# Mamba block and mixture of experts: tokens gathered by an on-chip inverse permutation and turned on TensorE

### Which function is being tuned?

```python
# x: (4, 512, 512); ctx: (4, 512, 256)
def ssm(ctx, z):                         # 4 sequences of 512 steps, 512 channels, 16 states
    u = silu(conv4(in_proj @ ctx) + conv_b)
    dt, B, C = split(x_proj @ u)         # 16, 16, 16 rows
    delta = softplus(dt_proj @ dt + dt_b)
    state = state * exp(delta * A) + (delta * u) * B     # a scan over the 512 steps
    return (sum_n(state * C) + D * u) * silu(z)
x = x + ssm(ctx, layernorm(x))

xt = layernorm(x).reshape(2048, 512)     # tokens
cw = combine_weights(xt @ gate_w.T)      # best 2 of 4 groups, then best 4 of 16 experts, weights add to 1
for e in range(16):                      # up: 704 x 512, down: 512 x 352
    out += cw[:, e:e+1] * (swiglu(xt @ up[e].T) @ down[e].T)
out += swiglu(xt @ shared_up.T) @ shared_down.T          # inner width 704: two experts of 352
x = x + out
```

### Which lines change?

- No `slots_dram` is filled and scattered to, and no padding rows are stored to it. VectorE instead builds one-hot tensors of each slot's tile and line (during shared blocks 4 to 10), and TensorE multiplies them in 64 matmuls of 395 columns into `pr`; the product holds, for each slot, its token and its weight (in three bfloat16 parts).
- GpSimd gathers the 128 rows of each routed tile straight from `rows_dram` into `xg` (one indirect DMA per tile), two blocks ahead, ahead of the adds of the block before the current one. Shared rows come by a plain DMA, once for both shared experts.
- TensorE turns each tile by 8 float16 transposes into PSUM, ahead of the up-projection, and ScalarE copies it to `xT`. The transposing DMAs are gone.
- In the scan, GpSimd and not VectorE writes the low half of the rows of the first three sequences; the two small copies beside it are gone.
- In the prologue the moments of x come ahead of the convolution, `silu(z)` stands between its tiles, and the first constants have a semaphore of their own.

The diff, cut to its core:

```diff
-            def load_xT(b, src):
-
-
-                wait(sp, up_done, b.n * NC - NC)
-
-                sp.sem_inc(x_turns, 1)
-                sp.dma_start_transpose(xT[:, b.s, :, 0:b.w], src.bitcast(F16)[:, 0:2 * H]).then_inc(xT_in[b.s], 16)
-
+            def load_xg(b):
+
+                wait(sp, tr_done, b.q - BT)
+                sp.dma_start(xg[:, b.x, :, :].bitcast(U32),
+                             rows_dram[b.q * P:b.q * P + TB, :].rearrange("(t p) c -> p t c", p=P)).then_inc(xg_row[b.x], 16)
...
-            sp.wait_ge(scattered, 16 * TOPK * NT)
-            sp.dma_start(meta[:, BT * NSB:, :],
-                         slots_dram[:, H:].rearrange("(t p) c -> p t c", p=P)).then_inc(meta_in, 16)
...
+            def low(b, c):
+
+                t = c + LC * b
+                pool.wait_ge(xn_ready, t + 1)
+                pool.wait_ge(hi_ready, t + 1)
+                pool.tensor_tensor(row[:, 0, H:2 * H], xn[:, 0, :], row[:, 0, 0:H], ALU.subtract).then_inc(row_ready, 1)
...
+                    if e == 1 and b:
+                        low(b - 1, q)
...
-            def scatter(k, tiles):
-                for t in tiles:
-                    pool.indirect_dma_start(out=slots_dram[:, :],
-                                            out_offset=bass.IndirectOffsetOnAxis(ap=slot[:, k, t:t + 1], axis=0),
-                                            in_=xr[:, t, :].bitcast(U32), in_offset=None).then_inc(scattered, 16)
...
+            def gather(b):
+
+                if isinstance(b.n, int) and b.n == NSB:
+                    pool.wait_ge(slots_ready, 1)
+                pool.wait_ge(tr_done, b.q - b.bt_prev)
+                pool.tensor_copy(source[:, b.s, 0:b.bt], tok_of[:, bass.ds(b.m - BT * NSB, b.bt)]).then_inc(source_ok, 1)
+                pool.wait_ge(source_ok, b.n - (NSB - 1))
+                pool.sem_inc(gather_turns, 1)
+                for t in range(b.bt):
+                    pool.indirect_dma_start(out=xg[:, b.s, t, :].bitcast(U32), out_offset=None,
+                                            in_=rows_dram[:, :],
+                                            in_offset=bass.IndirectOffsetOnAxis(ap=source[:, b.s, t:t + 1], axis=0)
+                                            ).then_inc(xg_in[b.s], 16)
...
+            def turn(cur, nxt, after):
+
+                if after is not None and after.routed:
+                    gather(after)
+                if not isinstance(cur.n, int) or cur.n:
+                    add(prev_of(cur))
+
...
+            silu_z(0, range(0, 2))
+            silu_first(ET - 2)
+            silu_z(0, range(2, ET))
...
+            def take_xT(b):
+
+                wait(act, up_done, b.n * NC - NC if b.routed else (b.n - 2) * NC)
+                for t in range(b.bt):
+                    act.wait_ge(tr_done, b.q + (t + 1))
+                    act.activation(xT[:, b.x, :, t * P:(t + 1) * P], tp[t][:], ACT.Copy).then_inc(xT_ready, 1)
...
+                if after is not None and after.turned:
+                    take_xT(after)
...
-                pe.wait_ge(xT_in[b.s], half_count(b.n, b.s, 16))
+                pe.wait_ge(xT_ready, b.q + b.bt)
...
+            def turn_xg(b):
+                pe.wait_ge((xg_in if b.routed else xg_row)[b.x], b.g * 16)
+                wait(pe, xT_ready, b.q)
+                for t in range(b.bt):
+                    for k in range(2 * KT):
+                        mm = pe.transpose(tp[t][:, k, :], xg[:, b.x, t, k * P:(k + 1) * P], ident16[:])
+                    mm.then_inc(tr_done, 1)
...
+                if after is not None and after.turned:
+                    turn_xg(after)
...
+                if cur is not None and isinstance(cur.n, int) and cur.n == INVERT_AT:
+
+                    pe.wait_ge(split_ready, 1)
+                    pe.wait_ge(rank_read, 1)
+                    values = in_tile[:].rearrange("p v a k -> p (v a) k")
+                    for k in range(KTN):
+                        mm = pe.matmul(pr[:, 0:NV * MAXT], in_line[:, :, k], values[:, :, k], start=(k == 0),
+                                       stop=(k == KTN - 1))
+                    mm.then_inc(inv_done, 1)
...
+            dve.wait_ge(x_in, 16)
+            moments(0)
...
-                        if e == 1:
-                            low(b - 1, q, 1)
...
-            conv(0, 1, 2)
-            dve.wait_ge(x_in, 16)
-            moments(0)
-            conv(0, 2, 2)
-            conv(0, 3, 2)
             norm_scale(0)
+            for e in range(1, ET):
+                conv(0, e, 2)
...
+            def route_tiles():
+
+                link(dve.tensor_tensor(in_tile[:, 0], rows3(count_up[:, 0:MAXT], KTN), cols3(tile_of[:], MAXT),
+                                       ALU.is_equal))
+
+            def route_lines(half):
+
+                lines = slice(half * (P // 2), (half + 1) * (P // 2))
+                dve.tensor_tensor(in_line[:, lines], rows3(count_up[:, lines], KTN), cols3(line_of[:], P // 2),
+                                  ALU.is_equal)
+
+            def route_token():
+                dve.tensor_tensor(in_tile[:, 1], in_tile[:, 0], cols3(t_kt[:], MAXT), ALU.mult)
+
+            def route_weight(v):
+                dve.tensor_tensor(in_tile[:, 2 + v], in_tile[:, 0], cols3(w_part[:, v], MAXT), ALU.mult)
+
+            def route_row():
+                dve.tensor_scalar(in_tile[:, 0], in_tile[:, 0], p_one[:], None, ALU.mult).then_inc(split_ready, 1)
+
...
+                link(dve.tensor_copy(inv[:].rearrange("p v a -> p (v a)"), pr[:, 0:NV * MAXT]))
+                dve.tensor_tensor(inv[:, 2], inv[:, 2], inv[:, 3], ALU.add)
+                dve.scalar_tensor_tensor(out=inv_t[:], in0=inv[:, 1], scalar=float(P), in1=inv[:, 0],
+                                         op0=ALU.mult, op1=ALU.add)
+                link(dve.tensor_scalar(inv_u[:], inv[:, 0], 0.5, None, ALU.is_lt))
+                dve.tensor_tensor(meta[:, BT * NSB:, 0].bitcast(F32), inv[:, 2], inv[:, 4], ALU.add)
+                dve.tensor_tensor(inv_u[:], inv_u[:], spare_row[:], ALU.mult)
+                link(dve.tensor_scalar(inv_t[:], inv_t[:], -1.0, 0.0, ALU.add, ALU.max))
+                dve.tensor_tensor(meta[:, BT * NSB:, 1], inv_t[:], inv_u[:], ALU.add)
+                dve.tensor_copy(tok_of[:], inv_t[:]).then_inc(slots_ready, 1)
...
+            routing = {0: (route_0,), 1: (route_1,), 2: (route_2,), 3: (route_3,), 4: (route_4, route_5),
+                       5: (route_tiles,), 6: (lambda: route_lines(0),), 7: (lambda: route_lines(1),),
+                       8: (route_token, lambda: route_weight(0)),
+                       9: (lambda: route_weight(1), lambda: route_weight(2)), 10: (route_row,),
+                       INVERT_AT + 1: (route_6,)}
```

More of the change, by code:

```diff
@@ L48 @@
 TILES = 2 * NA + 3 * NSMALL
-RW = 2 * H + 4
+RW = 2 * H
+KTN = TOPK * NT
+NV = 5
 assert NS == 2 and NA % 2 == 0 and NSB % 2 == 0
-SLOTS_AT = 4
 RANK_AT = 2
-PEELED = SLOTS_AT + 2
+INVERT_AT = 10
 WS = 64.0
@@ L70, in __init__ @@
         self.w = bt * P
+        self.routed = not isinstance(n, int) or n >= NSB
+        self.turned = self.routed or n % 2 == 0
+        self.x = s if self.routed else n // 2 % 2
+        self.q = t - BT * (NSB // 2) if self.routed else BT * (n // 2)
+        self.g = g if self.routed else n // 4 + 1
 def blk(n):
@@ L145, in build @@
         Cb = sb("Cb", [P, DS, L])
+        inp_w = sb("inp_w", [P, DM // P, H])
+        Ddiag = sb("Ddiag", [P, ET, P])
         Cf = Cb[:].rearrange("p n l -> p (n l)")
@@ L186, in build @@
         dest = sb("dest", [P, 2, BT], U32)
+        source = sb("source", [P, 2, BT], U32)
+        ident16 = sb("ident16", [P, P], F16)
+        zero_row = sb("zero_row", [P, H])
+        tok_of = sb("tok_of", [P, MAXT], U32)
+        place_hi = sb("place_hi", [P, KTN], U32)
+        place_lo = sb("place_lo", [P, KTN], U32)
+        tile_of = sb("tile_of", [P, KTN], BF16)
+        line_of = sb("line_of", [P, KTN], BF16)
+        w_kt = sb("w_kt", [P, TOPK, NT])
+        w_left = sb("w_left", [P, TOPK, NT])
+        w_part = sb("w_part", [P, 3, KTN], BF16)
+        p_one = sb("p_one", [P, 1])
+        t_kt = sb("t_kt", [P, KTN], BF16)
+        inv = sb("inv", [P, NV, MAXT])
+        inv_t = sb("inv_t", [P, MAXT])
+        inv_u = sb("inv_u", [P, MAXT])
+        spare_row = sb("spare_row", [P, MAXT])
         r_max = sb("r_max", [P, NT])
@@ L228, in build @@
         before = sb("before", [P, P])
-        xr = sb("xr", [P, NT, RW], F16)
+        xg = sb("xg", [P, 2, BT, RW], F16)
+        inverse_mem = ExitStack()
+        count_up = inverse_mem.enter_context(nc.sbuf_tensor("count_up", [P, P], BF16))
+        in_line = inverse_mem.enter_context(nc.sbuf_tensor("in_line", [P, P, KTN], BF16))
+        in_tile = inverse_mem.enter_context(nc.sbuf_tensor("in_tile", [P, NV, MAXT, KTN], BF16))
+        inverse_mem.close()
         def pb(name, shape=(P, 512), dt=F32):
             return ctx.enter_context(nc.psum_tensor(name, list(shape), dt))
```

(153 more changed lines are left out.)

45 lines of the change are left out of this document (19 added, 26 removed).

### What does the profiler show before the change?

One profiled execution on the slowest core, in us unless ns is written; L12 is line 12 of the kernel. 1 busy time (PEld: TensorE's weight loads), 2 busy tenths in 40 slices (PEclk: granted clock), 3 DMA queues, 4 the chain that ended last, 5 costly groups with the idle time before them and its releaser, 6 DMA issues.

```text
span 1368.0 us, 21443 instructions
## 1 busy us (share of the span) xinstructions
PE 1112.8 (81%) x6539; PEld 671.8 (49%) x6539; DVE 1040.0 (76%) x1748; ACT 654.7 (48%) x1118; POOL 609.0 (45%) x367
## 2 busy tenths in 40 slices
PE   5767777776677667759999875999998998989884
PEld 1222122322232223238776554777775776767673
DVE  3789999999989999967732224777776887788683
ACT  5744744465455635333121113555555765666562
POOL 1656664567546775620266662223322232232232
PEclk8789988999898999978999998999999999999997
DMA  3799330215011500047899989999999999999994
GB/s 106 274 315 294 144 132 18 77 61 193 23 39 56 215 31 32 0 133 205 145 184 185 203 177 223 262 270 272 268 278 275 335 291 314 299 290 289 310 292 54
DMA packets 191214, 258.61 MB, mean 189 GB/s; under 512 B 133232, under 2 KB 133360, under 8 KB 180160
## 3 DMA queue, kind: packets, MB, share of 16 engines
q1 hardware_dynamic: 169776, 210.54, 52.3%
q0 software_dynamic: 21104, 45.95, 18.5%
q10 hardware_dynamic: 288, 1.57, 0.3%
HBM read 153.01 MB, written 75.92 MB: 167 GB/s over the span
## 4 chain that ended last, share of the span: by engine, by line
DMA 35%; DVE 22%; issue 17%; PE 12%; POOL 6%; ACT 5%; DVEq 1%; POOLq 0%; SPq 0%; ACTq 0%
DMA out<-yb,dest 33%; DVE dA L1156 12%; PE yp L968 5%; DVE hc L1165 4%; POOL slots_dram L621 3%; PE pu L1030 3%; DVE u L1109 3%; POOL out L634 3%; DVE stat L1091 1%; PE py L1043 1%; DMA slots_dram<-xr,slot 1%; PE pp L909 1%; PE pp L898 1%; ACT dA L759 1%; ACT sz L699 1%
## 5 line engine op out<-in xcount | busy, mean ns | idle before, releaser
L1030 PE MATMUL pu<-xT,up_hl 128*128 128x256 f16 (+3 forms) x4608 | 461.1, 263 | 40.0 <-DVE up_hl L1227 27.3
L1030 PEld LDWEIGHTS pu<-xT,up_hl 128*128 128x128 f16 (+1 forms) x4608 | 420.6, 108 | 90.7 <-issue 37.2
L968 PE MATMUL yp<-hc,ident 128*128 128x512 f32 x512 | 313.4, 714 | 155.7 <-DVE hc L1165 155.4
L634 POOL DMA_INDIRECT out<-yb,dest x111 | 192.7, 1736 | 454.8 <-DMA out<-yb,dest 351.3
L575 POOL TENSOR_TENSOR dBu<-du,Bb 128x1024 f32<-128x1024 f32 x128 | 300.8, 2352 | 191.3 <-DVE dA L1156 191.1
L1156 DVE TENSOR_TENSOR_SCAN dA<-dA,dBu 128x512 f32<-128x512 f32 x256 | 310.3, 1218 | 41.5 <-ACT dA L759 41.4
L968 PEld LDWEIGHTS yp<-hc,ident 128*128 128x128 f32 x512 | 88.6, 210 | 362.9 <-DVE hc L1165 346.0
L1043 PE MATMUL py<-dn_hl,a_hl 128*128 128x512 f16 (+1 forms) x999 | 230.8, 384 | 15.2 <-DVE yb L1258 15.2
L759 ACT ACTIVATE dA<-delta,negA 128x512 f32<-128x512 f32 x256 | 171.0, 686 | 142.4 <-DVE hc L1165 142.1
L1227 DVE SCALAR_TENSOR_TENSOR up_hl<-up_raw,up_hl 128x704 f16<-128x704 f32 x200 | 176.9, 886 | 52.6 <-ACT up_hl L819 50.4
L819 ACT ACTIVATE up_hl<-up_raw 128x704 f16<-128x704 f32 x200 | 155.8, 780 | 105.0 <-DMA up_raw<-in_upT 101.0
(11 more groups left out here) (144 smaller groups left out, 621.5 us busy)
## 6 DMA issues: line engine op xcount, KB each, us to landing
up_raw<-in_upT SPq DMA_DIRECT2D x50, 1408.0 KB, 7.1
dn_raw<-in_downA SPq DMA_DIRECT2D x50, 512.0 KB, 8.3
Bb<-bc_dram SPq DMA_DIRECT2D x16, 1024.0 KB, 4.7
Cb<-bc_dram SPq DMA_DIRECT2D x16, 1024.0 KB, 4.8
slots_dram<-pad_row SPq DMA_DIRECT2D x1, 10280.0 KB, 40.5
slots_dram<-pad_row SPq DMA_DIRECT2D x1, 10023.0 KB, 74.7
dn_raw<-in_downB SPq DMA_DIRECT2D x50, 192.0 KB, 8.9
rows_dram<-row SPq DMA_DIRECT2D x16, 257.0 KB, 3.3
```

Of the source, the lines that this page charges most:

```text
L634: pool.indirect_dma_start(out=out[:, :], out_offset=bass.IndirectOffsetOnAxis(ap=dest[:, b.s, t:t + 1], axis=0), in_=yb[:, b.s, t, :], in_ ...
L968: pe.matmul(yp[n % 2][:], ident[:], hc[:, r, :], start=False, stop=False, skip_group_check=True).then_inc(sum_done, 1)
L1030: mm = pe.matmul(pu[c][0:m, half * TB:half * TB + b.w], up_hl[:, b.s, w, k, half * I + at:half * I + at + m], xT[:, b.s, v * KT + k, 0:b.w ...
```

### How long did it take before?

| what | value |
|---|---|
| median of 3 timed runs | 1394.07 us (1379.03 to 1394.57) |
| profiled execution | 1370.16 us, span 1368.0 us |
| PE / PEld busy | 1112.8 us (81%) / 671.8 us (49%) |
| DVE busy | 1040.0 us (76%) |
| ACT / POOL busy | 654.7 us (48%) / 609.0 us (45%) |
| DMA queue of SyncE and ScalarE (q1) | 169776 packets, 210.54 MB, 52.3% of 16 engines |
| GpSimd's DMA queue (q0) | 21104 packets, 45.95 MB, 18.5% |
| DMA issues of the part that changes | `slots_dram<-xr,slot` x64, `xT<-slots_dram` x48, `xT<-rows_dram` x16, `out<-yb,dest` x111 |

### Did it help?

The kernel now needs 5.4% more time.

The changed kernel takes 1457.34 us (median of 4 runs, 1455.88 to 1470.78) against 1386.55 us for the kernel before (4 runs, one more than above, 1376.73 to 1394.57): a ratio of 1.0536, 95% interval 1.0427 to 1.0644 (taken from the single runs; the quotient of the two medians is 1.0511). It is slower by about 71 us. In the two later sets of runs, those of the experiments, the kernel before took 1374.88 and 1385.83 us (7 runs each) and the changed kernel was not run again, so a difference between whole times of two sets is good to some 12 us; the stages in the traces are the finer measure.

A forecast was written before the change was run, and what follows sets the result against it. TensorE was taken as nearly full in the experts, VectorE as setting the scan's pace. Costs of 43 + 8 us against gains of 20 + 15 + 6 + 5, about level, less 14 us, gave 1380 us, range 1342 to 1416.

The forecast's parts named there:

- Scan: Scan, where VectorE sets the pace: twelve low halves, their small copies and a wait for ScalarE go, about 15 us gained.
- Inverse: Scatter stage, about 38 us lost: the inverse takes back about half with 64 matmuls and VectorE's one-hot operations; 20 gained.
- Gathers in the pairs: Pairs: gathers delay them a little; no size given beside it, though the sum has an unnamed cost of 8 us.
- 8 us of its sum: Second cost in the sum 43 + 8, not named there; gathers delaying the pairs a little is stated without a size.
- the late gather: Experts: gather behind a finished block's adds, 2 to 3 us per block over 48, about 1425 us; slower by over 2% 0.16.
- The transposes: Experts, TensorE: about 0.45 us per tile of 8, at most 0.9; about 43 us over 95 tiles, most on the path.
- TensorE as the limit of the big blocks: Experts: TensorE is already nearly full, a big block's 72 up and 18 down matmuls taking 11.75 us.
- The prologue: Prologue: the change gives about 6 us.
- the last adds: End of the kernel: the last adds land in 5 us where the DMA is less loaded; some 5 us gained.
- A further 14 us: Whole kernel: relief of other DMA waits and a lost clock back, taken as 14 us less.
- buys little: Experts: taking the DMA load (a share of 1.0 to 1.1) away gains little, as TensorE is nearly full.

### Why was the prediction wrong?

The forecast was 1380 us, no change to speak of, with some chance of slower; the measured time is 1457.34 us against 1386.55 before. The main cause is three delays in three stages, which add up: in the scan GpSimd stands waiting in front of work that VectorE needs (30 us), the inverse's matmuls read columns that lie far apart (34 us more than side by side), and the gathers of the pairs are issued too late (43 us). With all three put right the kernel took 1349.29 us.

- **Scan, +30 us.** The forecast took 15 us off here, because twelve low halves and two small copies leave VectorE, which sets the pace. That step failed: it counted the work and not the order. The work did leave, some 11 us of it (VectorE was busy 520.3 us in the scan instead of 531.6), but a wait that the forecast had at nothing came in. GpSimd runs ahead of VectorE to fill `dBu`; the low half needs ScalarE's high half, which comes only after the four decays of the quad. GpSimd waited for it 12 times, 70.3 us in all, and VectorE then waited 45.4 us for `dBu`, the inputs of its recurrence. With the subtraction back on VectorE the kernel took 1425.44 us, 31.9 us less. With GpSimd doing the same subtraction besides, on data that were ready, it took 1429.74 us and VectorE waited 1.9 us for `dBu`, so the wait is the cause and not the 1.15 us of work. The Trainium skill, page "PSUM — Partial Sum Buffer", section "Engine vs sequencer instructions", says that GpSimd's queue is strictly first in, first out; the 12 stalls of 5.9 us agree.
- **Inverse, 45 us instead of 19.** The forecast gave the inverse about half of the 38 us that the scatter stage had lost, some 19 us, for its matmuls and for VectorE's one-hot operations. The lost time was read rightly: the 16 shared blocks took 223.9 us before, against 16 times 11.75 = 188. The term that was mis-sized is the 64 matmuls, by themselves 44.83 us: 0.70 us each. TensorE waited for none of the one-hot operations. The 395 columns of each matmul lay 128 bytes apart; laid side by side the 64 took 10.95 us, and the kernel 1426.84 us, 30.5 us less. The clock of TensorE, which fell from 1.00 to 0.50 in the pass, was not the cause: a matmul started every 0.70 us at either.
- **Gathers in the pairs, 33 us of waits.** The forecast said that gathers would delay the pairs a little (it seems the 8 us of its sum), and named the late gather as the way to end slower: 2 to 3 us in each of 48 blocks, about 1425 us. (48 such waits are 96 to 144 us, so that sum does not give 1425.) The mechanism was right, its weight and its place were not: the 14 big blocks, 12.65 us each, hid it, and 25 blocks of the pairs waited 1.3 us each, 32.7 us in all. The two turns of a pair take TensorE 8.8 and 10.3 us, and the adds of the block just finished, the gathers behind them and a landing of 5 to 7 us did not fit in them. With the gather one turn earlier the waits were 0.7 us and the kernel took 1414.16 us, 43.2 us less, which is more than the waits; part of the rest is the clock, 0.95 from 1160 to 1260 us with the waits and 1.00 there without them, and what the remainder is stays open.

What was right:

- **The transposes.** A tile of 8 was put at 0.45 us, 43 us for 95 tiles. In the trace 16 transposes, two tiles, take 0.89 us (889.30 to 890.19), and a big block takes 12.65 us instead of 11.75. Over the 14 big blocks that is some 12.5 us; their stage grew by 9.7, since the kernel before had lost 2.5 us of it to waits and a slow start (167.0 us against 14 times 11.75). For the 51 tiles of the pairs the same price gives an estimate of 23 us.
- **TensorE as the limit of the big blocks.** With the DMA share down from 1.01 to 0.77 a big block without its transposes took 11.75 us, as before.
- **The prologue.** Forecast 6 us, measured 3.5; in the other kernels with the same prologue the first recurrence started 1.9 to 3.4 us earlier than before.

What else was off: the last adds were to give 5 us, but from TensorE's last matmul to the end it took 16.7 us instead of 17.4. A further 14 us were to come from other DMA waits and from TensorE's lost clock; the clock did not come back (mean 0.907 instead of 0.923). And taking DMA load away "buys little" held for the big blocks and not for the pairs. There the kernel before had lost 24.1 us of TensorE to waits (13.5 for the split weights, 5.9 without a releaser that the profile shows, 4.7 for transposing DMAs) and had a clock of 0.96. ScalarE's part of the split waited 101.0 us for the weights' DMA before and 13.9 after. With the gather early, the pairs and the end took 343.7 us against 358.8, in spite of the transposes. With all three put right together (low halves on VectorE, columns contiguous, gathers a turn earlier) the kernel took 1349.29 us, 0.9736 of the kernel before (0.9682 to 0.979). So the idea of the change, gather and turn on chip, gains; what lost 71 us is how three of its pieces were placed, laid out and timed.

### What carries over to other kernels?

Before moving work to an engine that is "only half busy", look at what it would wait for there, and what stands behind it in its order: twelve waits of 6 us in front of the next `dBu` made VectorE wait 45 us, against some 11 us of work that it was spared. Issue a gather as soon as its buffer is free, not behind the results of the block just finished; the turn it has to fit into is the shortest one, not the average. And a matmul whose columns lie far apart can cost four times one of the same size whose columns lie side by side: check the stride of the moving operand before taking a price from another row.

### What did the runs show of the hardware?

A matmul of 395 columns of bfloat16 took 0.17 us with the columns contiguous and 0.70 us with 128 bytes between them. The Trainium skill, page "Advanced Engine Details and Errata", section "SBUF Cachelines", says that accesses which each fall on another 16-byte line pay a penalty; these runs agree and give a size, a factor of 4.1. In the contiguous pass the weight loads alone were busy 10.79 of the 10.95 us, so the contiguous columns may take less still.

The granted clock fell while TensorE counted as busy throughout: in the strided pass it was 1.00 (2.4 GHz) from 793 to 797 us and 0.50 (1.2 GHz) from 801 us to the end at 838. The pass itself was no slower for it, with a matmul every 0.70 us at either level. The up-projection right behind, which began at 0.50, took 10.38 us instead of 7.86. With contiguous columns the clock stayed at 1.00.

The same subtraction of two 128x512 operands took 1.15 us on GpSimd. On VectorE it took 0.69 us after the scan, 1.04 us on average for the twelve in the scan, and 1.25 us for these when GpSimd did a subtraction of its own in the same quads; no run shows what slows it.
